# A graph and transformer layer on one core: score rows in four column quarters, and the last head summed by banks

### Which function is being tuned?

```python
# x: 1250 rows of 512; 40000 edges and a loop for each node; 8 heads
def gat_conv(x, src, dst, W, att_src, att_dst, bias, heads, out_ch):
    h = (x @ W).reshape(N, heads, out_ch)
    a_src = jnp.einsum('nhc,hc->nh', h, att_src)
    a_dst = jnp.einsum('nhc,hc->nh', h, att_dst)
    e = jax.nn.leaky_relu(a_src[src] + a_dst[dst], NEG_SLOPE)
    m = jax.ops.segment_max(e, dst, num_segments=N)
    ex = jnp.exp(e - m[dst])
    s = jax.ops.segment_sum(ex, dst, num_segments=N)
    alpha = ex / (s[dst] + 1e-16)
    out = jax.ops.segment_sum(h[src] * alpha[:, :, None], dst, num_segments=N)
    return out.reshape(N, heads * out_ch) + bias

xn = layernorm(x)
h = relu(gat_conv(xn, ..., heads=8, out_ch=128))          # layer 1
g = log_softmax(gat_conv(h, ..., heads=8, out_ch=64))     # layer 2
x = x + g + relu_attention(xn)                            # 8 heads of 64
x = x + ffn(layernorm(x))   # router to 64 experts, top 2, one shared FFN of 256
```

### Which lines change?

Four things are edited. (1) In `second_layer` the products of the score rows go to four column quarters of 32 (padded attention vectors), ACT copies all 128 partitions, and one TensorE product with a matrix of ones sums the quarters for the spread first row, for the rows and for the columns; DVE's addition is gone. (2) The last head of layer 2 takes its last three column tiles bank by bank; DVE finishes the first three row tiles, statistics and normalisation included, within the block, POOL adds the mix of five other tiles, ACT copies the raw sums of the other banks, and the next block finishes the other seven; the groups of tiles are 3, 4, 3 in place of 2, 4, 4, and the ten products with zeros are gone. (3) In the first stage the edges' transposes move behind the first slot of products, and the loads of x one half step earlier. (4) In layer 1's sums the loads of the values move behind the load of the rows.

```diff
+SIDE = 32
...
+            def next_x(u):
+                for i in range(2):
+                    t = 2 * u + i
+                    sp.wait_ge(xn_ready, t - 1)
+                    by_rows(sp, x_loaded, xs[i][:, :], x[t * R:(t + 1) * R, :])
+
+            next_x(1)
             for u in range(U):
...
                 for i in range(2):
+                    if i == 1 and u + 2 < U:
+                        next_x(u + 2)
                     t = 2 * u + i
...
+            def turn_edges():
+                pe.wait_ge(edges_float, 1)
+                for j in range(2):
+                    for r in range(ROWS):
+                        last = pe.transpose(p_cnt[j][0:R, 128 * r:128 * r + RW[r]], rowf[0:RW[r], j, r, :], ident[0:RW[r], 0:RW[r]])
+                    last.then_inc(edges_T, 1)
...
+                if slot == 0:
+                    turn_edges()
...
-                by_rows(sp, h1_loaded, haug[:, 1, :, :].rearrange("p t w -> p (t w)"), h1_dram[1].rearrange("r t w -> r (t w)"))
                 for u in range(1, PAIRS):
                     sp.wait_ge(exponents_ready, (2 * u - 1) * T)
+                    if u == 1:
+                        sp.wait_ge(weights, T)
                     load(2 * u, 0)
-                    if u + 1 < PAIRS:
-                        sp.wait_ge(h1_loaded, 32 * u)
-                        if u + 2 == PAIRS:
-                            sp.wait_ge(last_heads, 16)
-                        by_rows(sp, h1_loaded, haug[:, u + 1, :, :].rearrange("p t w -> p (t w)"), h1_dram[u + 1].rearrange("r t w -> r (t w)"))
+                    if u > 1:
+                        sp.wait_ge(h1_loaded, 32 * (u - 1))
+                    else:
+                        sp.wait_ge(last_heads, 16)
+                    by_rows(sp, h1_loaded, haug[:, u, :, :].rearrange("p t w -> p (t w)"), h1_dram[u].rearrange("r t w -> r (t w)"))
...
+                sp.dma_start(f.gnn_bias[:, :], gnn_bias[None, :].to_broadcast([R, s.D])).then_inc(bias_loaded, 16)
...
+                sp.wait_ge(last_loaded, 32 * T)
+                sp.wait_ge(ffn_loaded, 32)
...
-                dve.wait_ge(last_loaded, 32 * T + 48)
-                for d in range(T):
+
+                def with_bias(d):
                     dve.wait_ge(sums_out, H * T + d + 1)
-                    last = dve.tensor_tensor_reduce(out=f.x1[:, d, part], in0=f.x1[:, d, part], in1=f.gnn_bias[:, part], scale=1.0,
+                    return dve.tensor_tensor_reduce(out=f.x1[:, d, part], in0=f.x1[:, d, part], in1=f.gnn_bias[:, part], scale=1.0,
                                                     scalar=-3.0e38, op0=ALU.add, op1=ALU.max, accum_out=f.peaks[:, 0, d:d + 1])
+
+                dve.wait_ge(bias_loaded, 16)
+                for d in range(PB):
+                    last = with_bias(d)
                 done(last)
-                for d in range(T):
+                dve.wait_ge(last_loaded, 32 * T)
+                for d in range(PB):
                     last = dve.tensor_tensor(f.mix[:, d, part], f.mix[:, d, part], f.x1[:, d, part], ALU.add)
                 done(last)
-                for d in range(T):
+                for d in range(PB):
                     last = dve.bn_stats(f.stat[:, d, 0, :], f.mix[:, d, part])
+                for d in range(PB, T):
+                    with_bias(d).then_inc(biased, 1)
+                dve.wait_ge(bank_done, 1)
+                sums = p_o[1][0][0:R, 0:PB * OW].rearrange("p (d w) -> p d w", w=OW)[:, :, W:2 * W]
+                done(dve.tensor_scalar(total[:, 0:PB], sums[:, :, C], 1e-16, None, ALU.add))
+                done(dve.reciprocal(inv[:, 0:PB], total[:, 0:PB]))
+                for d in range(PB):
+                    last = dve.scalar_tensor_tensor(f.x1[:, d, f.early:s.D], sums[:, d, 0:C], inv[:, d:d + 1], f.gnn_bias[:, f.early:s.D],
+                                                    ALU.mult, ALU.add)
                 done(last)
+                f.row_statistics(dve, done, 0, PB)
+                for d in range(PB):
+                    f.normalise(dve, d)
+                dve.wait_ge(biased, T - PB)
+                dve.wait_ge(f.xn_ready, PB)
 
...
                 rows_without_last_head()
-            inverse_totals(H - 1, 1)
...
+            if ffn:
+                part = slice(0, f.early)
+                pool.wait_ge(last_loaded, 32 * T)
+                for n, d in enumerate(BY_POOL):
+                    pool.wait_ge(biased, n + 1)
+                    pool.tensor_tensor(f.mix[:, d, part], f.mix[:, d, part], f.x1[:, d, part], ALU.add).then_inc(mixed, 1)
+                pool.wait_ge(mixed, len(BY_POOL))
...
+            if ffn:
+                for b, (d0, d1) in enumerate(banks[1:], 1):
+                    act.wait_ge(bank_done, b + 1)
+                    sums = p_o[1][b][0:R, 0:(d1 - d0) * OW].rearrange("p (d w) -> p d w", w=OW)[:, :, W:2 * W]
+                    act.activation(last_raw[:, d0 - PB:d1 - PB, :], sums, ACT.Copy).then_inc(raw_out, 1)
+                act.wait_ge(raw_out, NB - 1)
...
+            def last_head(u):
+                h = 2 * u + 1
+                pe.wait_ge(sums_out, (h + 1) * T)
+
+                def part_of(d, j):
+                    return pe.matmul(p_o[1][d // PB][0:R, d % PB * OW:(d % PB + 1) * OW], p[j][0:R, d * R:(d + 1) * R],
+                                     kept(u, j, slice(0, OW)), start=j == 0 and d % PB == 0,
+                                     stop=j == T - 1 and (d % PB == PB - 1 or d == T - 1))
+
+                for j in range(T - LATE):
+                    pe.wait_ge(weights, h * T + j + 1)
+                    for d in range(T):
+                        last = part_of(d, j)
+                    last.then_inc(used, 1)
+                pe.wait_ge(weights, h * T + T)
+                for d0, d1 in banks:
+                    for d in range(d0, d1):
+                        for j in range(T - LATE, T):
+                            last = part_of(d, j)
+                    last.then_inc(bank_done, 1)
...
-                with pe.Fori(0, PAIRS) as u:
+                with pe.Fori(0, PAIRS - 1) as u:
                     for i in range(2):
                         head(u, i, kept)
+                head(PAIRS - 1, 0, kept)
+                last_head(PAIRS - 1)
...
-    SIDES, HALF_ROW = 2, 64
+    SIDES = 128 // SIDE
...
+        one_of_each, wide_att = sb("one_of_each_side", [128, 2 * H]), sb("w2_att_wide", [128, K, SIDE])
+        parts, rows, a_src = spare[0], rows_room[0:2 * H, :], spare
...
+        p_h, p_y, p_c = [p[0:R, :] for p in p_a[0:2]], [p[0:R, :] for p in p_b], p_b[1][0:R, :]
...
+            side = Chain(pool, side_chain)
+            side(pool.memset(wide_att[:, :, :], 0.0))
+            side(pool.tensor_copy(wide_att[:, :, 0:2 * H], w2att[:, :, :]))
+            side(pool.tensor_copy(one_of_each[:, :], ident[:, 0:2 * H]))
+            for q in range(1, SIDES):
+                side(pool.tensor_tensor(one_of_each[:, :], one_of_each[:, :], ident[:, q * SIDE:q * SIDE + 2 * H], ALU.add))
+            pool.sem_inc(sides_ready, 1)
...
-                act.activation(rows[:, c0:c0 + w], p_a[b][HALF_ROW:HALF_ROW + 2 * H, 0:w], ACT.Copy).then_inc(part_out, 1)
+                act.activation(parts[:, c0:c0 + w], p_a[b][:, 0:w], ACT.Copy).then_inc(part_out, 1)
+            for b, (c0, w) in enumerate(CB):
+                act.wait_ge(sum_done, b + 1)
+                act.activation(rows[:, c0:c0 + w], p_a[b][0:2 * H, 0:w], ACT.Copy).then_inc(row_out, 1)
...
-            def score_rows(b):
-                c0, w = CB[b]
-                dve.wait_ge(row_done, b + 1)
-                dve.wait_ge(part_out, b + 1)
-                dve.tensor_tensor(rows[:, c0:c0 + w], rows[:, c0:c0 + w], p_a[b][0:2 * H, 0:w], ALU.add).then_inc(row_out, 1)
...
+                if t == 1:
+                    pe.wait_ge(col_out, 1)
...
                 for k in range(K):
-                    at = k % SIDES * HALF_ROW
-                    last = pe.matmul(p_a[b][at:at + 2 * H, 0:w], w2att[:, k, :], hT[k][:, c0:c0 + w], start=k < SIDES, stop=k >= K - SIDES)
+                    at = k % SIDES * SIDE
+                    last = pe.matmul(p_a[b][at:at + SIDE, 0:w], wide_att[:, k, :], hT[k][:, c0:c0 + w], start=k < SIDES, stop=k >= K - SIDES)
                 last.then_inc(row_done, 1)
 
             def spread_first_row():
                 for b in range(3):
                     c0, c1 = b * BANK, min((b + 1) * BANK, N)
-                    pe.wait_ge(row_out, 3 if b else 2)
-                    last = pe.matmul(p_row[:, c0:c1], ident[0:2 * H, 0:1].to_broadcast([2 * H, 128]), rows[:, c0:c1], start=True, stop=True)
+                    pe.wait_ge(part_out, 3 if b else 2)
+                    last = pe.matmul(p_row[:, c0:c1], one_of_each[:, 0:1].to_broadcast([128, 128]), parts[:, c0:c1], start=True, stop=True)
                 last.then_inc(first_row, 1)
 
+            def sum_rows():
+                for b, (c0, w) in enumerate(CB):
```

(149 more changed lines are left out.)

37 lines of the change are left out of this document (9 added, 28 removed).

### What does the profiler show before the change?

One profiled execution on the slowest core, in us unless ns is written; L12 is line 12 of the kernel. 1 busy time (PEld: TensorE's weight loads), 2 busy tenths in 40 slices (PEclk: granted clock), 3 DMA queues, 4 the chain that ended last, 5 costly groups with the idle time before them and its releaser, 6 DMA issues. The chain is left out here.

```text
span 1062.1 us, 17828 instructions
## 1 busy us (share of the span) xinstructions
PE 997.3 (94%) x6739; PEld 753.9 (71%) x6739; DVE 842.6 (79%) x1198; ACT 484.7 (46%) x782; POOL 245.6 (23%) x331
## 2 busy tenths in 40 slices
PE   5999899998999999968999998999978999999697
PEld 4756566655566666658999998544438999999463
DVE  4539688703579997688999992699999999999845
ACT  1212212224466566845767674211105666676170
POOL 3010202001334786441111110011001121111033
PEclk9999999999999999989999999899997999999889
DMA  7210201006244200369999992655528999996003
GB/s 248 80 40 21 72 27 59 20 20 225 92 141 119 83 25 32 125 130 248 234 240 200 220 203 71 196 140 140 115 95 210 213 205 197 192 259 148 0 1 96
DMA packets 44268, 137.61 MB, mean 130 GB/s; under 512 B 7185, under 2 KB 12737, under 8 KB 41402
## 3 DMA queue, kind: packets, MB, share of 16 engines
q0 software_dynamic: 15728, 62.56, 29.2%
q1 hardware_dynamic: 25684, 68.73, 20.8%
q10 hardware_dynamic: 2794, 5.50, 1.5%
HBM read 65.77 MB, written 19.81 MB: 81 GB/s over the span
## 5 line engine op out<-in xcount | busy, mean ns | idle before, releaser
L1464 PE MATMUL p_sums<-h,work 125*125 x1400 | 159.8, 277 | 4.2 <-ACT work L1418 4.2
L1464 PEld LDWEIGHTS p_sums<-h,work 125*125 125x125 f32 x1400 | 158.5, 190 | 4.5 <-issue 4.5
L1464 PE MATMUL p_sums<-h,counts_then_work 125*125 x1400 | 157.3, 274 | 1.6 <-ACT counts_then_work L1418 1.6
L1464 PEld LDWEIGHTS p_sums<-h,counts_then_work 125*125 125x125 f32 x1400 | 155.9, 188 | 1.8 <-issue 1.8
L973 ACT ACTIVATE relu_scores<-p_scores 125x500 f32<-125x500 f32 x200 | 102.9, 594 | 78.3 <-PE p_scores L1122 78.3
L1418 ACT ACTIVATE counts_then_work<-counts_then_work,a_src_times_slope 125x1250 f32<-125x1250 f32 x80 | 106.6, 1336 | 68.4 <-DMA counts_then_work<-weights_then_logs 40.1
L1418 ACT ACTIVATE work<-work,a_src_times_slope 125x1250 f32<-125x1250 f32 x79 | 103.6, 1334 | 53.0 <-DVE work L1328 27.5
L1323 DVE SCALAR_TENSOR_TENSOR counts_then_work<-weights_then_shift_rows,a_src_times_rest 128x1250 f32<-128x1250 f32 x80 | 118.5, 1511 | 4.0 <-PE p_sums L1464 3.7
L1323 DVE SCALAR_TENSOR_TENSOR work<-weights_then_shift_rows,a_src_times_rest 128x1250 f32<-128x1250 f32 x76 | 112.8, 1515 | 4.0 <-PEq L802 3.1
L1136 PE MATMUL p_heads<-relu_scores,v 125*64 125x250 f32 x800 | 95.4, 380 | 0.0
L1032 DVE CUSTOM_DVE_ANT_0 weights_then_logs<-weights_then_logs 125x1250 bf16<-125x1250 f32 x40 | 63.7, 1592 | 24.3 <-ACT weights_then_logs L955 20.9
(11 more groups left out here) (305 smaller groups left out, 1445.9 us busy)
## 6 DMA issues: line engine op xcount, KB each, us to landing
counts_then_work<-weights_then_logs POOLq DMA_DIRECT2D x48, 625.0 KB, 8.5
weights_then_shift_rows<-shift_rows SPq DMA_DIRECT2D x16, 1250.0 KB, 7.1
work<-weights_then_logs POOLq DMA_DIRECT2D x31, 625.0 KB, 8.6
weights_then_logs<-a_src_rows SPq DMA_DIRECT2D x8, 625.0 KB, 14.7
h_rows<-weights_then_logs SPq DMA_DIRECT2D x10, 451.5 KB
counts_then_work<-a_src_rows SPq DMA_DIRECT2D x7, 625.0 KB, 3.9
h<-h_rows SPq DMA_DIRECT2D x3, 1128.8 KB
weights_x<-in_L_mix_w_qkv ACTq DMA_DIRECT2D x3, 1024.0 KB, 17.2
```

The source lines that it names most:

```text
L1464: last = pe.matmul(p_o[i][d // PB][0:R, d % PB * OW:(d % PB + 1) * OW], p[j][0:R, d * R:(d + 1) * R], values, start=j == 0 and d % PB == 0 ...
```

### What were the times without the change?

| What | Value |
|---|---|
| time, median of 3 runs (lowest to highest) | 1061.29 us (1059.99 to 1064.46) |
| the profiled execution: own time, span | 1063.88 us, 1062.1 us |
| mean granted TensorE clock, as a share of full speed | 0.972 |
| PE busy | 997.3 us, 94% of the span |
| DVE busy | 842.6 us, 79% |
| ACT busy | 484.7 us, 46% |
| POOL busy | 245.6 us, 23% |
| layer 2's products (L1464, one of its two groups), 1400 passes | 159.8 us, 4.2 us idle before |
| `see` (L1709, the larger group), 56 looks | 77.9 us, 1460 ns each, 0.9 us idle before |

### Did it help?

Run time went down by 1.6%.

The changed kernel took 1045.60 us (median of 4 runs, 1042.10 to 1047.89) against 1061.96 us for the kernel before (median of 4 runs): a ratio of 0.9842, with a 95% interval of 0.9806 to 0.9877. It is 16.4 us faster, 1.6%.

The account below looks back on a forecast made before the run. Two stretches with idle engines carry the change: DVE waits for TensorE before layer 2's looks, and TensorE waits for DVE's normalisation at the end. 4 + 6.5 + 0.5 = 11 us off, so 1050 us, range 1045 to 1056.

Parts of the forecast that it names:

- the moved edge transposes fill a wait of one or two microseconds at the start: At the kernel's start, moved edge transposes fill a wait of one or two microseconds unless weights arrive late; 0.5 us.
- Score rows: Before layer 2's looks, four overlapping column quarters cut the score rows from 8.5 to about 4.3 us; 4 us taken off.
- The sum of the rows behind the spread: In second_layer, the sum product for the rows runs behind the spread and is hidden, so it costs nothing.
- The end: Behind layer 2's last head, earlier transposes and one tile less left behind them save 6.5 us.
- The first part: At the end, first transposes start near 990 and the second lot's near 1003, which is 4.5 us earlier.
- The second part: Behind the second lot's transposes, one tile less is left, about 2 us of router and hidden products.
- The slower case that was named: Lower TensorE clock in the first group, last hidden products waiting for gelu, late value loads: 1067 us; slower, chance 0.04.
- The forecast of "faster": For the whole kernel, a time below the kernel before, chance 0.84, with 0.12 for the same.

### Why was the prediction right in its time and wrong in its parts?

**Main cause.** The largest part of the gain came from the first stage (projections and edge counts), 8.1 of the 18.8 us between the two profiled executions, and most of that from the loads of x, which SP now issues ahead of the second store of layer 1's rows and of the store of the score row. Alone in the kernel before, this order took the time from 1062.86 to 1055.48 us, a ratio of 0.9933 (0.9907 to 0.9958). With the loads put back alone, the changed kernel took 1049.73 us in place of 1045.60. The mechanism is that SP issues its transfers in order: the loads were issued at 67.35, behind stores that wait for ACT's rows. DVE, which also works in order, stood still for 11.45 us in its statistics of x, with the one-hots (0/1 matrices) of the next edges behind them, and TensorE then waited four times for one-hots, 4.57 us in all. With the loads issued at 34.72, all four waits are gone.

**The step that failed: "the moved edge transposes fill a wait of one or two microseconds at the start", entered with 0.5 us, and the moved loads of x not entered at all.** The stage became 8.1 us shorter. About 1.1 us had been won by the first value products, where the moved transposes count, though executions with the transposes in the same place differ there by up to 0.7 us. About 5.4 us are the waits for one-hots with what hangs on them. The other 1.7 us are a fall of the clock behind one of these waits in the profile before (granted 0.72, 2.4 GHz partly replaced by 1.2), which another execution with the same wait did not have; that part is luck. The prediction had looked at what bounds the two stages where it saw idle engines, and had not asked in the first one who waits for x. The row was there: DVE's 29.3 us of waits for x, in five places, in the waits of the kernel before.

**Score rows, forecast 4 us: right, and for the reason given.** It was that products in four column quarters overlap as those in two halves do, and that the looks behind them start and end earlier by as much. The products took 4.33 us in place of 8.50, and with halves in place of quarters they took 8.55 us again, with the stage 4.1 us longer. The first look comes 4.6 us earlier after the stage's start, and since the looks run on without a break this carries over to the stage's end, which comes 5.1 us earlier; the other 0.5 us lie in the start of the next stage (TensorE idle there for 5.10 us in place of 5.64). The sum of the rows behind the spread is hidden, as forecast.

**The end, forecast 6.5 us: too large, and won in another place.** It gave 4.1 us. The forecast had two parts: the second lot's transposes (of the tiles that DVE normalises in the FFN's block, eight before and seven now) 4.5 us earlier, and about 2 us less behind them for one tile less.

The first part did not come: these transposes start 23.3 us behind the last head, in the kernel before 21.0. The forecast had TensorE start the FFN's block 3.5 us behind its last head; it was 7.4 us. The reason is POOL: while its additions ran, DVE's additions of the bias took 1.55 us in place of 0.62, and DVE came to the first bank's sums 4 us late. Without POOL's additions they took 0.62 us, the block began 3.5 us behind the last head, as forecast, and the second lot's transposes 19.7 us behind it. The second reason is the clock: the first group's router passes ran at a granted clock of 0.50 and took 5.30 us, where the same 24 passes take 2.83 us at full clock, and its 16 hidden passes took 6.33 us where those of the last group, of the same size, take 5.29. So TensorE, and not DVE, was the later one at the second lot: its transposes start at 995.14, and DVE had begun to normalise that lot at 991.90.

The second part gave more: from the second lot's transposes to the end it is 48.2 us in place of 54.6. But 3.4 of these 6.5 us are a lower clock in the profile before, where the last 32 router passes took 4.60 us and 16 hidden passes of 500 columns 9.44, while passes of the same size took 3.71 and 6.96 in the same execution. The kernel before with only the loads of x moved, whose end is the same, had its low clock in the first group: there the two parts are 23.9 and 51.1 us, so that the changed kernel wins 0.6 us in the first and 3.0 in the second.

**The slower case that was named.** In it the dropped zero products were to leave TensorE at its lower clock through the first group of the FFN, the last hidden products to wait for ACT's gelu, and late loads of values to stall layer 1. The lower clock was there, but idle time ahead of the block does not explain it: with 6.8 us of products put in front of the block the router's passes still took 5.30 us, behind a stretch of transposes in which TensorE was at work for only 1.66 of 3.60 us, and the time was 1045.88 us. Nor do the zero products keep the clock up each time: in the kernel before with only the loads of x moved, which has them, the first group ran at a granted clock of 0.54. The cause of the fall stays open. The other two parts did not come: the last hidden products waited for nothing, and with the later loads of layer 1's values that stage was 1.2 us shorter.

So the gain was 16.4 us where 11 had been forecast, and the time, 1045.60 us, lies only 0.6 us inside the range of 1045 to 1056. That it lies inside is partly luck. By the stages of the profiled executions, whose difference is 2.4 us larger than that of the medians, the forecast had 7.6 us too little in the first stage, about 1 us too little in layer 1's sums and as much in the stage of the score rows, and 2.4 us too much at the end. With the loads of x put back alone the kernel took 1049.73 us, the forecast time: what the prediction had counted comes out in sum, with errors that cancel, and the loads of x are what it left out. The forecast of "faster" is right in that the whole interval of the ratio lies below 1.

### What carries over to other kernels?

A queue that issues in order hands a wait of one transfer to all behind it: a load that an engine needs soon should not stand behind a store that waits for another engine's result, and the waits of the whole kernel, not only of the stage that a change names, show which load that is. When idle time is what a change removes, compare the stages' lengths first, since totals of busy time can hide it (DVE's was 842.6 us before and 842.4 after). An engine that takes work over from another can slow that one down: the price of POOL's help was more than twice DVE's time for each addition beside it (1.55 us in place of 0.62). And a gain read from one pair of profiles holds their clocks as well: the profile before had 5.1 us of lower clock in two places, the profile after 3.5 in a third.

### What did the runs show of the hardware that was not expected?

- While POOL added two operands of 125 x 448 from SBUF (7.28 us for five), DVE's additions of the same size took 1.55 us each in place of 0.62, one after each of POOL's: the two engines took turns. The Trainium skill, SBUF — State Buffer, section "SBUF: two separate sides", says that a DVE operation with two SBUF inputs and a GpSimd operation that reads SBUF lock one pair of ports against each other for a whole instruction. The trace agrees: seven additions in a row at 0.62 us without POOL, five of seven at 1.55 us with it.
- TensorE's clock did not keep what it had been given: after 6.8 us of unbroken products at a granted clock of 1.00, and a stretch behind them in which it was at work for 1.66 of 3.60 us, the next stretch had 0.50. The same wait of 2.37 us in the first stage was followed by a clock of 0.72 in one execution and of 1.00 in another, and 16 hidden passes of 500 columns took 6.8 us in some executions and 9.3 in others. Single runs of one kernel lie 5 to 12 us apart here; how much of that is the clock was not measured.
